# Two of a head's 64 gathers as single-row transfers, issued by SyncE and ScalarE

## The diff under test

Slots 30 and 31 of a head (the last two of tile 1) are now fetched row by row, and GpSimd issues 62 gathers. VectorE multiplies the two columns of row numbers by 1,024, the bytes of a row, and transposes the result. SyncE and ScalarE read byte offsets from it into registers, 32 at a time, and address the table as a line of bytes. SyncE issues 160 of the 256 rows, ScalarE 96: 32 between the diagonals of tile 3, 32 before the kv copy of tile 3, and 32 between the diagonals of tile 0 of the next head. TensorE waits for each of the two slots on a semaphore of its own.

```diff
 GROUP = 8
 GROUPS = TOPK // GROUP
 RING = NT * GROUPS
-SPT, SPK = 1, TOPK - 1
-SP_RING = GROUPS * SPT + SPK // GROUP
-SP_ROWS = 16 * P
+FAR_T, FAR_K, FAR = 1, TOPK - 2, 2
+FAR_SLOT = TOPK * FAR_T + FAR_K
+FAR_RING = FAR_SLOT // GROUP
+FAR_ROWS = 16 * P
+ROW_BYTES = 4 * 2 * D
+SP_SHARE = [(0, 0), (0, 32), (0, 64), (0, 96), (1, 0)]
+ACT_IN_LAST, ACT_ALONE, ACT_IN_FIRST = [(1, 32)], [(1, 64)], [(1, 96)]
+ACT_SHARE = ACT_IN_LAST + ACT_ALONE + ACT_IN_FIRST
 HEADS = B * NH
 HX = D + 2
...
         prec = sb("prec", [P, NT])
+        rows_bytes = rows[:, :, :].bitcast(U8)
+        table_bytes = table.bitcast(U8).rearrange("r c -> (r c)")
         wpkT_sb = rows[0:DK, 0:8, :].rearrange("p a b -> p (a b)")
         keysT_sb = rows[0:DK, 8:16, :].rearrange("p a b -> p (a b)")
         wgT_sb = [rows[:, 16 + g, 0:D] for g in range(2)]
...
                 sp.sem_inc(turn_sp, 1)
                 sp.dma_start(out_v[:, ds(NT * b, NT), :], yb[:, :, :]).then_inc(y_out, 16)
-            def fetch_rows(H, par, quarters):
-
-                for q in quarters:
-                    if q == 0:
-                        sp.wait_ge(sp_index_ready, H + 1)
+            def fetch_rows(H, par, share):
+
+                for i, p0 in share:
+                    if (i, p0) == SP_SHARE[0]:
+                        sp.wait_ge(far_at_ready, H + 1)
                         sp.sem_inc(turn_sp, 1)
-                        sp.wait_ge(kv_group, GROUPS * (NT * H + SPT) + SPK // GROUP + 1)
+                        sp.wait_ge(kv_group, GROUPS * (NT * H + FAR_T) + FAR_K // GROUP + 1)
                         sp.sem_inc(turn_sp, 1)
-                    at = 32 * q + TOPK * SPT + SPK
-                    _, index = nc.values_load_multi_w_load_instructions(
-                        sp_index[at:at + 1, par, :], engines=[mybir.EngineType.SP], min_val=0,
-                        max_val=NH * NKV - 1,
+                    _, at = nc.values_load_multi_w_load_instructions(
+                        far_at[p0 + i:p0 + i + 1, par, :], engines=[mybir.EngineType.SP], min_val=0,
+                        max_val=(NH * NKV - 1) * ROW_BYTES,
                         skip_runtime_bounds_check_because="a row number is a head's offset plus two key numbers under 128")
-                    if q == 3:
-                        sp.sem_inc(sp_index_used, 1)
+                    if (i, p0) == SP_SHARE[-1]:
+                        sp.sem_inc(sp_far_at_used, 1)
                     for r in range(32):
-                        p = 32 * q + r
-                        sp.dma_start(rows[p:p + 1, TOPK * SPT + SPK, :], table[ds(index[r], 1), :])\
-                            .then_inc(sp_row_in, 16)
+                        sp.dma_start(rows_bytes[p0 + r:p0 + r + 1, FAR_SLOT + i, :],
+                                     table_bytes[ds(at[r], ROW_BYTES)].unsqueeze(0)).then_inc(far_row_in[i], 16)
             with sp.Fori(0, B - 1) as b:
                 load_adj(b + 1)
                 load_x(b + 1)
                 for h in range(NH):
-                    fetch_rows(NH * b + h + 1, (h + 1) % 2, (0, 1, 2))
+                    fetch_rows(NH * b + h + 1, (h + 1) % 2, SP_SHARE[:-1])
                     if h == NH - 1:
                         store_y(b)
-                    fetch_rows(NH * b + h + 1, (h + 1) % 2, (3,))
+                    fetch_rows(NH * b + h + 1, (h + 1) % 2, SP_SHARE[-1:])
             for h in range(NH - 1):
-                fetch_rows(NH * (B - 1) + h + 1, (h + 1) % 2, (0, 1, 2, 3))
+                fetch_rows(NH * (B - 1) + h + 1, (h + 1) % 2, SP_SHARE)
             for t in range(NT):
                 sp.wait_ge(y_used, B * NH + t + 1)
                 sp.dma_start(out_v[:, NT * (B - 1) + t, :], yb[:, t, :]).then_inc(y_out, 16)
...
                         pool.wait_ge(kv_group, GROUPS * (NT * H + t) + g + 1)
                         pool.sem_inc(turn_pool, 1)
-                        for k in range(GROUP - 1 if ring == SP_RING and not all_rows else GROUP):
+                        for k in range(GROUP - FAR if ring == FAR_RING and not all_rows else GROUP):
                             pool.indirect_dma_start(
                                 rows[:, GROUP * ring + k, :], None, table,
                                 bass.IndirectOffsetOnAxis(
...
                     if k % GROUP == 0:
                         pe.wait_ge(diag_ready, GROUPS * n + k // GROUP + 1)
                         ring = slot // GROUP
-                        if ring == SP_RING:
-                            pe.wait_ge(row_in[ring], 16 * (GROUP - 1) * (H + 1) + 16)
+                        if ring == FAR_RING:
+                            pe.wait_ge(row_in[ring], 16 * (GROUP - FAR) * (H + 1) + 16 * FAR)
                         else:
                             pe.wait_ge(row_in[ring], 16 * GROUP * (H + 1))
-                    if slot == TOPK * SPT + SPK:
-                        pe.wait_ge(sp_row_in, SP_ROWS * H + 1)
+                    if FAR_SLOT <= slot < FAR_SLOT + FAR:
+                        pe.wait_ge(far_row_in[slot - FAR_SLOT], FAR_ROWS * H + 1)
                     last = mm(kv_ps[:, 0:2 * D], diag[:, t % 2, k, :], rows[:, slot, :],
                               start=(k == 0), stop=(k == TOPK - 1))
                     if k % GROUP == GROUP - 1:
...
                 A(wexp[:, par, t, :], best[:, par, t, :], ACT.Exp, bias=nbest[:, par, t:t + 1],
                   accum_out=wsum[:, par, t:t + 1]).then_inc(wexp_ready, 1)
-            def diagonals(H, par, t):
+            def load_at(H, par, share):
+
+                i, p0 = share
+                if share == ACT_SHARE[0]:
+                    act.wait_ge(far_at_ready, H + 1)
+                    act.sem_inc(turn_act, 1)
+                    act.wait_ge(kv_group, GROUPS * (NT * H + FAR_T) + FAR_K // GROUP + 1)
+                    act.sem_inc(turn_act, 1)
+                _, at = nc.values_load_multi_w_load_instructions(
+                    far_at[p0 + i:p0 + i + 1, par, :], engines=[mybir.EngineType.Activation], min_val=0,
+                    max_val=(NH * NKV - 1) * ROW_BYTES,
+                    skip_runtime_bounds_check_because="a row number is a head's offset plus two key numbers under 128")
+                if share == ACT_SHARE[-1]:
+                    act.sem_inc(act_far_at_used, 1)
+                return at
+
+            def fetch_row(share, at, r):
+                i, p0 = share
+                act.dma_start(rows_bytes[p0 + r:p0 + r + 1, FAR_SLOT + i, :],
+                              table_bytes[ds(at[r], ROW_BYTES)].unsqueeze(0)).then_inc(far_row_in[i], 16)
+
+            def fetch_rows(H, par, shares):
+                for share in shares:
+                    at = load_at(H, par, share)
+                    for r in range(32):
+                        fetch_row(share, at, r)
+
+            def diagonals(H, par, t, H_rows=None, par_rows=None, shares=()):
                 if t == 0:
                     act.wait_ge(wgt_ready, H + 1)
+                if t == 0 and shares:
+                    act.sem_inc(turn_act, 1)
+                part = TOPK // max(1, len(shares))
                 for k in range(TOPK):
+                    if shares and k % part == 0:
+                        share = shares[k // part]
+                        at = load_at(H_rows, par_rows, share)
                     last = A(diag[:, t % 2, k, :], ident[:, :], ACT.Copy, scale=wgt[:, par, t, k:k + 1])
                     if k % GROUP == GROUP - 1:
                         last.then_inc(diag_ready, 1)
+                    if shares:
+                        n = 32 // part
+                        for r in range(n):
+                            fetch_row(share, at, n * (k % part) + r)
             def copy_kv(H, par, t):
                 act.wait_ge(kv_group, GROUPS * (NT * H + t + 1) + RING)
...
             def attend(H, par):
                 for it in range(NT):
                     row_exp(H, it)
-                diagonals(H + 1, 1 - par, 0)
+                diagonals(H + 1, 1 - par, 0, H + 1, 1 - par, ACT_IN_FIRST)
                 act.wait_ge(o_ready, H + 1)
                 A(oT[:, :], qoy_ps[:, :], ACT.Copy).then_inc(o_copied, 1)
...
                         if step is not None:
                             early(b + 1, step)
                         if t + 1 < NT:
-                            diagonals(H, h % 2, t + 1)
+                            if more and t + 1 == 3:
+                                diagonals(H, h % 2, t + 1, H + 1, (h + 1) % 2, ACT_IN_LAST)
+                            else:
+                                diagonals(H, h % 2, t + 1)
+                        if more and t == 3:
+                            fetch_rows(H + 1, (h + 1) % 2, ACT_ALONE)
                         copy_kv(H, h % 2, t)
                         if more:
                             best_exp(H + 1, (h + 1) % 2, t)
...
                 c = mark(V.tensor_reduce(row_f[:, :], pick[:, :, :], AX.X, ALU.add))
                 after(c)
```

(30 more changed lines are left out.)

## What the kernel has to compute

```python
def _pk(x, Wq_pk, pk_keys):                      # product-key lookup
    q = (x @ Wq_pk).reshape(b, n, P, HEADS, DIM_KEY).transpose(2, 0, 1, 3, 4)
    sim = jnp.einsum('pbnhd,pkhd->pbnhk', q, pk_keys)
    scores, idx = jax.lax.top_k(sim, PK_TOPK)
    index = (idx[0][..., :, None] + (idx[1] * NUM_KEYS)[..., None, :]).reshape(b, n, HEADS, 256)
    score = (scores[0][..., :, None] + scores[1][..., None, :]).reshape(b, n, HEADS, 256)
    final_scores, pk_idx = jax.lax.top_k(score, 16)
    return jax.nn.softmax(final_scores, axis=-1), jnp.take_along_axis(index, pk_idx, axis=-1)

q = (x @ Wq).reshape(b, n, HEADS, DIM) * DIM ** (-0.5)
kv_scores, indices = _pk(x, Wq_pk, pk_keys)
ind = indices + (jnp.arange(HEADS) * NUM_KV)[None, None, :, None]
k = jnp.einsum('bnhk,bnhkd->bnhd', kv_scores, keys_table[ind])
v = jnp.einsum('bnhk,bnhkd->bnhd', kv_scores, values_table[ind])
sim = jnp.where(causal, jnp.einsum('bihd,bjhd->bhij', q, k), neg)
out = jnp.einsum('bhij,bjhd->bhid', jax.nn.softmax(sim, axis=-1), v)
return out.transpose(0, 2, 1, 3).reshape(b, n, HEADS * DIM) @ Wo
```

## The kernel as it stood

| | |
|---|---|
| median of 3 | 10,268.24 us (10,266.72 to 10,277.23) |
| the profiled execution | 10,269.66 us, span 10,267.9 us |
| busy, TensorE / VectorE / ScalarE / GpSimd | 7,364.3 / 5,564.4 / 4,097.5 / 7,658.0 us |
| chain that ended last, by engine | GpSimd 67%, issue 23%, TensorE 5%, VectorE 3% |
| granted TensorE clock, mean | 0.862 |
| transfers, mean | 109 GB/s |

### One profiled run, no edit

One profiled execution on the slowest core, in us unless ns is written; L12 is line 12 of the kernel. 1 busy time (PEld: TensorE's weight loads), 2 busy tenths in 40 slices (PEclk: granted clock), 3 DMA queues, 4 the chain that ended last, 5 costly groups with the idle time before them and its releaser, 6 DMA issues.

```text
span 10267.9 us, 163257 instructions
## 1 busy us (share of the span) xinstructions
PE 7364.3 (72%) x29040; PEld 5620.2 (55%) x29040; DVE 5564.4 (54%) x23827; ACT 4097.5 (40%) x12195; POOL 7658.0 (75%) x8075
## 2 busy tenths in 40 slices
PE   6777767777677776767767677676776767777666
PEld 4555555555555555555555555555555555555544
DVE  5555555555555555555555555555555555555543
ACT  3433444344344443434444344443443444334323
POOL 3777777777777777777777777777777777777777
PEclk8888889888888888988888888898888888888888
DMA  2334333333333333343333333333333333333333
GB/s 77 107 107 114 107 113 108 107 113 107 113 108 108 112 107 114 108 113 107 107 113 108 114 107 107 114 108 113 107 107 113 108 113 107 107 114 108 108 107 102
DMA packets 447971, 1114.81 MB, mean 109 GB/s; under 512 B 146851, under 2 KB 180003, under 8 KB 446532
## 3 DMA queue, kind: packets, MB, share of 16 engines
q0 software_dynamic: 387120, 1057.61, 36.2%
q1 hardware_dynamic: 59796, 46.36, 1.6%
HBM read 1099.19 MB, written 4.19 MB: 107 GB/s over the span
## 4 chain that ended last, share of the span: by engine, by line
POOL 67%; issue 23%; PE 5%; DVE 3%; POOLq 1%; ACT 1%; DMA 0%; SPq 0%; DVEq 0%; ACTq 0%
POOL rows L309 67%; PE bank L455 2%; PE bank L468 0%; PE bank L395 0%; DMA rows<-table,row_i 0%; PE bank L385 0%; PE bank L397 0%; POOLq L306 0%; PE bank L366 0%; DVE pick L960 0%; DVE pick L963 0%; DVE row_f L966 0%; PE bank L427 0%; PE bank L437 0%; PE bank L471 0%
## 5 line engine op out<-in xcount | busy, mean ns | idle before, releaser
L309 POOL DMA_INDIRECT rows<-table,row_i x8065 | 7656.7, 949 | 2591.7 <-issue 2448.7
L455 PE MATMUL bank<-rows,diag 128*128 128x256 f32 x16384 | 4501.7, 440 | 1612.6 <-DMA rows<-table,row_i 1605.2
L455 PEld LDWEIGHTS bank<-rows,diag 128*128 128x128 f32 x16384 | 3655.7, 226 | 2425.4 <-issue 1616.3
L652 ACT ACTIVATE diag<-ident,wgt 128x128 f32<-128x128 f32 x8192 | 2441.3, 389 | 3.4 <-DVE wgt L981 3.4
L658 ACT ACTIVATE kv<-bank 128x256 f32<-128x256 f32 x512 | 195.6, 382 | 4451.7 <-PE bank L455 4451.7
L918 DVE MAX8 half<-bank 128x8 f32<-128x128 f32 x1024 | 255.8, 290 | 2007.7 <-PE bank L437 1994.5
L960 DVE TENSOR_TENSOR pick<-bank,pos 128x864 f32<-128x864 f32 x512 | 541.4, 1057 | 17.6
L963 DVE TENSOR_TENSOR pick<-pick,bank 128x864 f32<-128x864 f32 x512 | 539.4, 1054 | 17.7
L966 DVE TENSOR_REDUCE row_f<-pick 128x16 f32<-128x864 f32 x512 | 539.1, 1053 | 17.7
L468 PE MATMUL bank<-kT,qT 128*128 128x128 f32 (+3 forms) x1024 | 424.7, 500 | 172.3 <-DVE kT L999 172.3
L665 ACT ACTIVATE prob<-bank,nrow 128x128 f32<-128x128 f32 (+3 forms) x512 | 269.8, 527 | 648.5 <-DVE nrow L987 648.5
(11 more groups left out here) (132 smaller groups left out, 7944.5 us busy)
## 6 DMA issues: line engine op xcount, KB each, us to landing
rows<-table SPq DMA_DIRECT2D x16256, 1.0 KB
rows<-table,row_i POOLq DMA_INDIRECT x8065
adj_sb<-adjT SPq DMA_DIRECT2D x16, 1024.0 KB, 6.1
xb<-x_in SPq DMA_DIRECT2D x16, 256.0 KB, 6.6
out<-yb SPq DMA_DIRECT2D x15, 256.0 KB, 2.8
w_sb<-w SPq DMA_DIRECT2D x2, 1024.0 KB
rows<-wpkT SPq DMA_DIRECT2D x1, 512.0 KB
rows<-keysT SPq DMA_DIRECT2D x1, 512.0 KB
```

The costliest lines, as they stand in the source:

```text
L309: pool.indirect_dma_start(rows[:, GROUP * ring + k, :], None, table, bass.IndirectOffsetOnAxis(ap=row_i[:, par, t, GROUP * g + k:GROUP * g ...
L455: last = mm(kv_ps[:, 0:2 * D], diag[:, t % 2, k, :], rows[:, slot, :], start=(k == 0), stop=(k == TOPK - 1))
L652: last = A(diag[:, t % 2, k, :], ident[:, :], ACT.Copy, scale=wgt[:, par, t, k:k + 1])
```

## Forecast, written ahead of the run

GpSimd's row gathers were taken to stay the limit: 127 x 1.253 = 159 us saved moves the end from 10,268 to about 10,109 us. The prediction was 10,118 us, range 10,095 to 10,400 us.

## On the chip

The edit cost 2.2% of the run time.

The change takes 10,494.07 us (median of 4, 10,487.5 to 10,501.44) against 10,269.49 us: 2.2% slower, ratio 1.0218 (95% interval 1.0205 to 1.0231). The profiled execution has a span of 10,490.5 us. The median is 376 us above the forecast of 10,118 us and outside its range.

The account below looks back on a forecast made before the run.

Parts of the forecast that it names:

- One gather of 1.253 us less in 127 heads is worth 159 us.: GpSimd's row gathers: if nothing else becomes the limit, the end moves from 10,268 to about 10,109 us.
- VectorE's extra multiplication, taken to be off the path: On VectorE: the extra small multiplication was claimed to lie off the path; no size was given.
- SyncE can issue 160 rows a head, at about 0.32 us a row and 62 us in all.: SyncE's row issue: 62 us with byte offsets, 75 us at the old pace, against a new head of 77.7 us.
- A row costs ScalarE about 0.32 us, and part of it overlaps with the diagonals.: ScalarE's 96 rows: 31 us at 0.25 us a row, 45 us at 0.40; up to 10 us per head may overlap.
- The loss named as the strongest, 0.40 us a row: ScalarE's loop overruns by about 6 us per head, TensorE and the ring wait; near 10,870 us; slower overall 0.31.
- Of ScalarE's 35 us of idle time ahead of the kv copies, 29 us can be used.: ScalarE before the kv copies: net load 21 to 35 us per head against 29 us; at 0.32 us it just fits.
- TensorE's late start after a longer diagonal block is caught up while it would otherwise wait for gathered rows.: On TensorE, after a longer diagonal block: the delay is absorbed by its waits for gathered rows; no size was given.

## Review

### Why the prediction was wrong

The main cause: ScalarE's 32 rows between the diagonals of tile 0 stand in front of its copy of oT (the transposed attention output, from which TensorE makes y), and so hold up TensorE for 8.9 us a head (1,129.9 us over 127 heads, 132.4 us before); behind that idle time TensorE runs at a low clock, and 32 more rows ahead of the kv copy of tile 3 hold it up again (343.6 us, 53.3 us before). Together they make the loop of ScalarE, TensorE and VectorE 3.0 us a head longer on the mean than GpSimd's gathers, so that GpSimd waits 585.4 us for row numbers, 138.8 us before. With those rows issued right behind the copy, and nothing else altered, the kernel takes 10,108 us instead of 10,494 us.

Four waits of the kernel before, on which these figures and the steps below rest (us in all, times, longest us):

```profile
PE bank L455 <- DMA rows<-table,row_i: 1605.2, 419, 8.2
PE bank L491 <- ACT oT L678: 132.4, 127, 1.2
PE bank L461 <- ACT kv L658: 53.3, 101, 0.6
ACT oT L678 <- PE bank L509: 38.3, 42, 1.0
```

- *One gather of 1.253 us less in 127 heads is worth 159 us.* Right: without any row on ScalarE the kernel took 10,110 us, 160 us below the kernel before, and with all rows fetched and the block of tile 0 behind the copy of oT it took 10,108 us. VectorE's extra multiplication, taken to be off the path, is in both.
- *SyncE can issue 160 rows a head, at about 0.32 us a row and 62 us in all.* Right to within a few us. Its rows start 0.32 us apart in the median, and it waits 2,106 us over 127 heads for its offsets, 16.6 of about 81 us a head in the change, so it is occupied for about 64 us.
- *A row costs ScalarE about 0.32 us, and part of it overlaps with the diagonals.* Right: 32 rows alone take 10.2 to 10.5 us, and 16 diagonals with 32 rows about 11 us, where the two apart would take 4.8 and 10.3 us: some 4 us overlap, 8 us over the two blocks where up to 10 were allowed. The loss named as the strongest, 0.40 us a row, did not happen; the kernel lost with the row at its forecast price.
- *Of ScalarE's 35 us of idle time ahead of the kv copies, 29 us can be used.* This step failed. It added up idle time and added up blocks, as if any block could fill any gap. The idle time lay ahead of the kv copies. Even there 32 rows in a row came late: TensorE's wait for those copies ahead of its transposes of k went from 53.3 to 343.6 us. Ahead of the copy of oT ScalarE had waited 38.3 us in the whole kernel, 0.3 us a head, and there a third of the rows was put. The same rows in the same number fit when a third of them stands right behind that copy.
- *TensorE's late start after a longer diagonal block is caught up while it would otherwise wait for gathered rows.* This failed too. Those waits were 1,605 us in all, 12.6 us a head, more than the 7.9 us by which the wait for oT grew. But the other blocks delay TensorE as well, and the late start is followed by slow matmuls: in one head of each kernel the y matmuls take 2.07 instead of 1.16 us, the query 2.05 instead of 1.10, and the stretch to the end of the next tile 0 14.4 instead of 10.8 us, at a granted clock of 0.71 instead of 1.00. Over all heads the difference is smaller, 0.44 against 0.29 us for a y matmul and 1.13 against 0.92 us for a query matmul, since the kernel before had slow ones too. With TensorE kept busy by useless matmuls through the same delay the clock stayed at 1.00 there and the kernel took 10,199 us, though with a higher clock over the run than before the change (0.896 against 0.862). The sum had no term for the clock, though it was in the profile.
- The rows ahead of the kv copy of tile 3 count as well: without them the kernel took 10,210 us, with the wait for oT (1,084.4 us) and the low clock (0.70) nearly unchanged. The loop has to exceed GpSimd's pace as a whole before anything is lost, and 3.0 us a head on the mean was the excess. The parts of the loss are thus not to be added: 284 us come back without that block, 295 us with TensorE kept busy, and all 384 us with a better place for the rows of tile 0. How much each part costs by itself stays open.

The Trainium skill says on the page "TensorE: Matmul & The Clock Gate", in Part 1 on the clock gate, that the clock follows how busy TensorE has lately been and falls from 2.4 to 1.2 GHz when it idles. The trace agrees: the matmuls right behind the 9 us take close to twice their time (2.07 for 1.16 us), and with filler in place of the idle time they do not.

### What to carry to other kernels

Idle time of an engine is usable only where it lies: before work is put on a second engine, look up which wait of which neighbour stands next in its order, and put the work behind the instruction that the busiest chain needs, not ahead of it. Where a delay falls on TensorE, count the slower matmuls that follow it beside the delay. When a gain is bounded by one engine's pace, compare that pace with the whole length of every other loop, and take a surplus of a few us as none.

### What the runs showed of the hardware

- Useless matmuls paid: 2,286 of them (18 in each of 127 heads), put where TensorE had idled for 9 us, made the changed kernel 295 us faster (10,494 to 10,199 us), and the granted clock rose from 0.821 to 0.896 on the mean over the run.
- ScalarE's issue of transfers hid about 4 us of 4.8 us of diagonals. A diagonal with two rows took 0.64 us as a rule, what two rows take alone (0.32 us each), so the issue sets the pace and the diagonals run beside it; but the copy that stands behind them in ScalarE's order waited for the issue.
- With a byte offset in the register in place of a row number, SyncE's single-row transfers started 0.32 us apart in the median instead of 0.41 us.
